# Storing the second half's normalized rows to memory, and scattering them later beside the first half's expert tiles

### What is the reference?

```python
x = x + L0_attn(layernorm(x))      # short convolutions, delta rule, 16 heads
x = x + L0_ffn(layernorm(x))       # the mixture of experts below
x = x + L1_attn(layernorm(x))      # state-space scan
x = x + L1_ffn(layernorm(x))       # fp6 block quantization, one matmul

# L0_ffn
topk_idx, topk_w = _gate(x, gate_w, gate_bias)          # 8 of 32 experts a token
g = einsum('th,eih->eti', x, expert_gate)
u = einsum('th,eih->eti', x, expert_up)
outs = einsum('eti,ehi->eth', silu(g) * u, expert_down)
final = (gathered(outs, topk_idx) * topk_w[:, :, None]).sum(1)
return final + shared_mlp(x)
```

### What was edited?

Blocks 0 to 7 are scattered as before. The normalized rows of blocks 8 to 15 are stored as they stand to a new scratch array `scr_xn`, by a DMA that ScalarE issues, and ScalarE's buffer is free when that store has landed. When all routing is done, GpSimd loads these blocks back, one block ahead, into a buffer of the second phase (`late`) and scatters them with two scatters under way. SyncE starts the first half's tiles when the scatters of the first half have landed, and waits for the others ahead of the second half's first tile. The zero stores that close the experts' parts in the second half's array move from the end of the first phase to between the first half's tile loads, one in four tiles. `idx` grows to hold all blocks, and `oh2` and `sum2` move to the memory of the second phase.

```diff
+    xns = nc.dram_tensor("scr_xn", [NB - HB, P, NC * D], F32, kind="Internal").ap()
...
-        idx = sb("idx", [P, 2, NC, TOPK], I32)
+        idx = sb("idx", [P, NB, NC, TOPK], I32)
...
+        late = sb("late", [P, 2, NC, D])
...
         # SyncE
-            def clear_ends(h):
-
+            def clear_end(h, e):
                 sp.wait_ge(s_ztab, h + 1)
-                for e in range(E):
-                    at = sp.value_load(ztab[0:1, h, e:e + 1], min_val=0, max_val=ROWS - TILE)
-                    sp.dma_start(xs[h][bass.ds(at, TILE), :].rearrange("(p r) d -> p (r d)", r=2), zeros[:])\
-                        .then_inc(s_zero, 16)
+                at = sp.value_load(ztab[0:1, h, e:e + 1], min_val=0, max_val=ROWS - TILE)
+                sp.dma_start(xs[h][bass.ds(at, TILE), :].rearrange("(p r) d -> p (r d)", r=2), zeros[:])\
+                    .then_inc(s_ends[h], 16)
...
                 if j == HB + 1:
-                    clear_ends(0)
-            clear_ends(1)
+                    for e in range(E):
+                        clear_end(0, e)
             sp.wait_ge(s_tab, HALVES)
-            sp.wait_ge(s_zero, 16 * 2 * HALVES * E)
-            for n in range(2):
-                sp.wait_ge(s_scat[n], 16 * NC * TOPK * NB // 2)
+            sp.wait_ge(s_zero, 16 * HALVES * E)
+            sp.wait_ge(s_ends[0], 16 * E)
+            for way in range(2):
+                sp.wait_ge(s_scat[way], SENT * HB)
...
             for t in range(NT):
+                if t == NTH:
+                    sp.wait_ge(s_ends[1], 16 * E)
+                    for way in range(2):
+                        sp.wait_ge(s_scat[way], SENT * NB)
                 load_tile(t)
+                if t % 4 == 3 and t < 4 * E:
+                    clear_end(1, t // 4)
...
         # GpSimd
-            for i in range(NB):
-                pool.wait_ge(s_idx, i + 1)
+            def scatter(i, rows, under_way):
                 for c in range(NC):
                     for k in range(TOPK):
-                        sent = i // 2 * NC * TOPK + c * TOPK + k
-                        if c or k:
-                            pool.wait_ge(s_scat[i % 2], 16 * sent)
-                        elif i:
-                            pool.wait_ge(s_scat[(i - 1) % 2], 16 * ((i - 1) // 2 + 1) * NC * TOPK)
+                        n = (NC * i + c) * TOPK + k
+                        landed = n - under_way
+                        if landed >= 0:
+                            pool.wait_ge(s_scat[landed % 2], 16 * (landed // 2 + 1))
                         nc.gpsimd.indirect_dma_start(
-                            xs[i // HB][:, :], bass.IndirectOffsetOnAxis(idx[:, i % 2, c, k:k + 1], 0),
-                            xn_r[:, i % 2, c, :], None).then_inc(s_scat[i % 2], 16)
+                            xs[i // HB][:, :], bass.IndirectOffsetOnAxis(idx[:, i, c, k:k + 1], 0),
+                            rows[:, c, :], None).then_inc(s_scat[n % 2], 16)
+
+            def load_rows(i):
+                nc.gpsimd.dma_start(late[:, i % 2].rearrange("p c d -> p (c d)"), xns[i - HB])\
+                    .then_inc(s_late[i % 2], 16)
+
+            for i in range(HB):
+                pool.wait_ge(s_idx, i + 1)
+                scatter(i, xn_r[:, i % NR], 1)
+            pool.wait_ge(s_idx, NB)
+            pool.wait_ge(s_tab, HALVES)
+            for way in range(2):
+                pool.wait_ge(s_xr[way], 16 * (NB - HB) // 2)
+            load_rows(HB)
+            for i in range(HB, NB):
+                for way in range(2):
+                    pool.wait_ge(s_scat[way], SENT * i)
+                if i + 1 < NB:
+                    load_rows(i + 1)
+                pool.wait_ge(s_late[i % 2], 16 * ((i - HB) // 2 + 1))
+                scatter(i, late[:, i % 2], 2)
...
         # ScalarE
             def route_rows(p):
-                if p >= 2:
-                    act.wait_ge(s_scat[p % 2], 16 * NC * TOPK * (p // 2))
-                rows("route", p, xn_r[:, p % 2], x_res)
+                if NR <= p < HB + NR:
+                    for way in range(2):
+                        act.wait_ge(s_scat[way], SENT * (p - NR + 1))
+                elif p >= NR:
+                    act.wait_ge(s_xr[p % 2], 16 * ((p - NR - HB) // 2 + 1))
+                rows("route", p, xn_r[:, p % NR], x_res)
+
+            def keep_rows(p):
+                act.wait_ge(s_xn["route"], p + 1)
+                act.dma_start(xns[p - HB], xn_r[:, p % NR].rearrange("p c d -> p (c d)")).then_inc(s_xr[p % 2], 16)
...
+                if Ps and p >= HB:
+                    keep_rows(p)
```

More of the change, by code:

```diff
@@ L84, in network_kernel @@
     HB = NB // HALVES
+    NR = 2
     CAP = B * T // HALVES + TILE
@@ L119, in network_kernel @@
         steps_y = sb("steps_y", [P, HALVES, E])
-        oh2 = sb("oh2", [P, NC, TOPK, E])
-        sum2 = sb("sum2", [P, NC, TOPK])
         ones_all = sb("ones_all", [P, P])
@@ L187, in network_kernel @@
         o_rs = sb1("o_rs", [P, NC * H])
-        xn_r = sb1("xn_r", [P, 2, NC, D])
+        xn_r = sb1("xn_r", [P, NR, NC, D])
         xT1 = sb1("xT1", [P, G, N])
@@ L219, in network_kernel @@
         y2 = sb("y2", [P, NY, 2, D])
+        oh2 = sb("oh2", [P, NC, TOPK, E])
+        sum2 = sb("sum2", [P, NC, TOPK])
+        late = sb("late", [P, 2, NC, D])
         NG = 6
@@ L293, in network_kernel @@
         s_scat = [sem(f"s_scat{n}") for n in range(2)]
+        s_xr = [sem(f"s_xr{n}") for n in range(2)]
+        s_late = [sem(f"s_late{n}") for n in range(2)]
         s_dA, s_dB, s_dP, s_dT = (sem(f"s_d{n}") for n in "ABPT")
@@ L298, in network_kernel @@
         s_zero = sem("s_zero")
+        s_ends = [sem(f"s_ends{h}") for h in range(HALVES)]
         s_xt = [sem(f"s_xt{n}") for n in range(NX)]
@@ L323, in network_kernel @@
         CHUNKS = NC * NB
+        SENT = 16 * NC * TOPK // 2
         block = ctx.enter_context(nc.Block())
@@ L468, in route_turn @@
                 pe.wait_ge(s_xn["route"], p + 1)
-                turn_rows("RT", p, xn_r[:, p % 2], g)
+                turn_rows("RT", p, xn_r[:, p % NR], g)
             def logits(p):
@@ L1555, in positions @@
                 st.wait(dve)
-                st.did(V.tensor_scalar(idx[:, p % 2], pos8[:, p], -1.0, None, ALU.add))
+                st.did(V.tensor_scalar(idx[:, p], pos8[:, p], -1.0, None, ALU.add))
                 st.did(V.tensor_tensor(oh1, posv[:].unsqueeze(2).broadcast_to([P, NC, TOPK, E]),
```

### What does the profiler show before the change?

One profiled execution on the slowest core, in us unless ns is written; L12 is line 12 of the kernel. 1 busy time (PEld: TensorE's weight loads), 2 busy tenths in 40 slices (PEclk: granted clock), 3 DMA queues, 4 the chain that ended last, 5 costly groups with the idle time before them and its releaser, 6 DMA issues.

```text
span 3720.8 us, 109753 instructions
## 1 busy us (share of the span) xinstructions
PE 2641.5 (71%) x46188; PEld 1990.6 (54%) x46188; DVE 2150.6 (58%) x4702; ACT 1565.5 (42%) x2625; POOL 1059.8 (28%) x1028
## 2 busy tenths in 40 slices
PE   4578877777776787764305999997898988743444
PEld 2345555545554555453204888885677777522222
DVE  4878888877887888772301222212454444676675
ACT  4455554544444454511102444444554545432231
POOL 0001333333332333323331000004434431366661
PEclk8778888888887788865657999998999999866766
DMA  6001111111114111111235999997788887433331
GB/s 238 8 9 39 58 59 58 57 51 55 60 61 147 60 60 52 48 55 50 87 114 176 305 305 303 305 317 243 248 278 269 274 273 242 128 93 96 99 90 35
DMA packets 240350, 511.79 MB, mean 138 GB/s; under 512 B 38771, under 2 KB 63861, under 8 KB 239733
## 3 DMA queue, kind: packets, MB, share of 16 engines
q1 hardware_dynamic: 133396, 270.32, 22.3%
q0 software_dynamic: 49152, 134.28, 11.6%
q10 hardware_dynamic: 57312, 100.16, 7.4%
HBM read 303.82 MB, written 200.80 MB: 136 GB/s over the span
## 4 chain that ended last, share of the span: by engine, by line
DMA 56%; PE 27%; issue 7%; DVE 5%; ACT 3%; POOL 1%; SPq 0%; ACTq 0%; POOLq 0%; DVEq 0%
DMA scr_xs<-xn_r,idx 41%; DMA yg<-scr_ys,idx_y 14%; PE ps L629 12%; PE ps L637 6%; PE ps L618 3%; DVE tmp L1426 1%; DVE tu L1429 1%; DVE conv L1356 1%; PE ps L706 1%; PE ps L377 1%; PE ps L669 1%; DMA out<-x 1%; POOL yg L869 1%; PE ps L688 1%; PE ps L364 0%
## 5 line engine op out<-in xcount | busy, mean ns | idle before, releaser
L851 POOL DMA_INDIRECT scr_xs<-xn_r,idx x512 | 536.2, 1047 | 1456.2 <-DMA scr_xs<-xn_r,idx 1113.5
L869 POOL DMA_INDIRECT yg<-scr_ys,idx_y x512 | 523.3, 1022 | 1129.2 <-DMA scr_ys<-y 576.7
L629 PE MATMUL ps<-xT,wr 128*128 128x256 f32 x2544 | 616.9, 386 | 0.0
L1721 DVE TENSOR_TENSOR h<-sg,ps 128x256 f32<-128x256 f32 x318 | 132.9, 419 | 823.7 <-ACT sg L1106 823.3
L629 PEld LDWEIGHTS ps<-xT,wr 128*128 128x128 f32 x2544 | 469.9, 194 | 61.7 <-issue 8.6
L1748 DVE SCALAR_TENSOR_TENSOR x<-yg,wsel,x 128x256 f32<-128x256 f32 x512 | 247.9, 485 | 230.2 <-DMA yg<-scr_ys,idx_y 211.8
L637 PE MATMUL ps<-wr,h 128*128 128x256 f32 x1272 | 334.3, 386 | 61.2 <-DVE h L1721 34.6
L914 ACT ACTIVATE xT<-ps 128x512 f32<-128x512 f32 x382 | 225.2, 594 | 207.8 <-PE ps L618 172.7
L618 PE MATMUL ps<-identity,xt 128*128 128x128 f32 x1272 | 196.0, 278 | 149.3 <-DMA xt<-scr_xs 149.3
L637 PEld LDWEIGHTS ps<-wr,h 128*128 128x128 f32 x1272 | 243.2, 193 | 102.2 <-DVE h L1721 37.0
L914 ACT ACTIVATE y<-ps 128x512 f32<-128x512 f32 x318 | 189.8, 597 | 205.3 <-PE ps L637 205.3
(11 more groups left out here) (244 smaller groups left out, 4248.5 us busy)
## 6 DMA issues: line engine op xcount, KB each, us to landing
wr<-in_wexp SPq DMA_DIRECT2D x318, 384.0 KB, 4.5
xt<-scr_xs SPq DMA_DIRECT2D x318, 256.0 KB, 4.3
scr_ys<-y ACTq DMA_DIRECT2D x318, 256.0 KB, 4.3
scr_xs<-zeros SPq DMA_DIRECT2D x128, 256.0 KB
x_in<-in_x SPq DMA_DIRECT2D x64, 128.0 KB
x_res<-in_x SPq DMA_DIRECT2D x64, 128.0 KB
scr_xs<-xn_r,idx POOLq DMA_INDIRECT x512, 2.7
scr_x<-x_res SPq DMA_DIRECT2D x16, 512.0 KB
```

The costliest lines, as they stand in the source:

```text
L629: last = pe.matmul(ps[:, bank, half * TILE:(half + 1) * TILE], wr[:, t % NW, at:at + EI], xT2[:, t % NH, k, :], start=k == 0, stop=k == G - 1)
L851: nc.gpsimd.indirect_dma_start(xs[i // HB][:, :], bass.IndirectOffsetOnAxis(idx[:, i % 2, c, k:k + 1], 0), xn_r[:, i % 2, c, :], None).the ...
L869: nc.gpsimd.indirect_dma_start(yg[:, n % NG, k, :], None, ys[h][:, :], bass.IndirectOffsetOnAxis(idx_y[:, i, c, k:k + 1], 0))\
```

### How fast was the old version?

| | |
|---|---|
| median of 3 runs | 3705.23 us (3702.59 to 3726.01) |
| the profiled execution's own time | 3722.77 us |
| its span | 3720.8 us |
| PE, PEld, DVE, ACT, POOL busy | 71%, 54%, 58%, 42%, 28% of the span |
| granted clock of TensorE, mean | 0.827 |
| DMA traffic | 511.79 MB, mean 138 GB/s |

### What was expected?

One-at-a-time stores bound the first phase, then GpSimd's 680 us of moved stores. Tiles start about 260 us earlier, the second half near 2415 to 2430 us instead of 2498: 3705 - 75 = 3630 us, between 3550 and 3730.

### Did it help?

Run time went down by 2.7%.

The kernel takes 3610.91 us (median of 8 runs, 3600.86 to 3625.05) against 3713.21 us before on the same chips: a ratio of 0.9726, 95% interval 0.9702 to 0.975, so 2.7% faster. The profiled execution's span is 3603.8 us.

A forecast was written before the change was run, and what follows sets the result against it.

The forecast's parts named there:

- The start of the tiles: End of the first phase: tables near 1735 us, so the first half's tiles start about 260 us earlier.
- the last three: Last three blocks of the first phase: less than the estimated 90 us each, since they lack whole stages.
- DMA as a bound of the next stretch: First half's tiles: 442 us tile traffic, 108 us stores, about 40 us zero stores and reloads; near 620 us at 0.95.
- GpSimd's own pace: Stores beside the first half's tiles: 2.55 us each, 655 us, plus 25 us of bubbles at block borders, 680 us.
- The way to a slower kernel: Moved stores land in 7 us or more on saturated DMA: 3.5 us each, 900 us, ending near 3845 us; slower 0.10.

### Why the total was right, and two of its steps were not

**What happened.** Before, the indirect stores of the first phase went one at a time, about 3.27 us each, and so 104.5 us for each block of 32; compute needs less (93 us a block on average where the stores don't hold it). The change takes 256 of the 512 stores off this path, and the first half's tiles start at 1737.6 us instead of 1995.1: 257.5 us won. It then makes the second half's tiles wait for these stores. The stretch from the first tile load to the first gather grows from 503.3 to 645.7 us, of which SyncE stands 126.2 us in one wait for the stores; most of the rest is the tiles' own pace, 3% slower beside them (2523 matmuls in 500 us, 2515 in 483 us before). From the first gather to the end it is 1222.4 us before and 1220.5 after. The remainder is the gain: 117 us of span, 102 us of median.

**The main cause is the depth, not the place.** Depth is how many stores are under way at a time, place the phase in which the second half's stores are made; the change alters both. The old path was long because each store waited for the landing of the one before. Two under way in the first phase, with nothing moved, brought the kernel before to 3465.85 us (ratio 0.9349, interval 0.9323 to 0.9375), against 3610.91 us (0.9726, 0.9702 to 0.975) for the change: the tiles then start as early (1732.9 us) and run undisturbed (503.5 us). The changed kernel with one store under way in the second phase took 3941.52 us in one run, slower than the 3707.86 us of the kernel before on the same chip, with TensorE idle for 461 us in one piece. So the move by itself loses, and the change wins because it came with a depth of two. The five kernels side by side, from their traces:

| stores of the second half | first tile load | to first gather | to the end | span |
|---|---|---|---|---|
| first phase, 1 under way (before) | 1995.1 | 503.3 | 1222.4 | 3720.8 |
| first phase, 2 under way | 1732.9 | 503.5 | 1216.4 | 3452.8 |
| second phase, 1 under way | 1746.0 | 973.5 | 1220.2 | 3939.7 |
| second phase, 2 under way (the change) | 1737.6 | 645.7 | 1220.5 | 3603.8 |
| second phase, 4 under way | 1732.6 | 531.3 | 1222.2 | 3486.1 |

**Step by step**, against a forecast of 3630 us:

- *The start of the tiles* was forecast near 1735 us, by taking ScalarE's 14.4 us of waiting for a buffer off each block's 104.5 us and shortening the last blocks. It is 1737.6 us. The last rows come 113 us earlier (1704.6 instead of 1817.9), and from these to the first tile load it is 33 us instead of 177, since no stores are left to drain. So the mechanism was right, but that the hit is so close is luck: the last rows had been forecast near 1650 us (1704.6 measured), since a block was put at 90 us and took 94, and the last three were cut shorter than they were; the way from the last rows to the first tile was put at 85 us and took 33. Two errors of some 50 us cancelled.
- *DMA as a bound of the next stretch* (tile traffic of 442 us plus 108 for the stores and 40 for the rest, near 620 us) was wrong, though it was not the term that set the forecast. A busy share of 0.92 was read as nearly full. With 173 of the 256 stores beside them the first half's tiles took 500 us at 358 GB/s and a share of 1.00. With four under way all the stores went beside the tiles, and the stretch from the first tile load to the first gather took 531 us, with DMA at 387 and 396 GB/s in two windows of 100 us and 495 and 511 tile matmuls there, where an undisturbed one has 530. So the added busy times of the DMA engines were no bound here. That the second half's first load came 624 us behind the first half's, close to this 620, is chance: DMA stood at a share of 0.27 in the last 112 us of it.
- *GpSimd's own pace* was forecast as 2.55 us a store and 680 us in all; the second half's first load comes 624 us behind the first half's (2361.3 - 1737.6). The term was mis-sized because it took one price for all stores. With the pauses between blocks the forecast is 2.66 us a store (680 / 256). Beside the tiles a store took 2.89 us, so more, for 173 of them; the 83 that were left when the tiles had ended took 1.40 us each. The sum had no such second part, and the two errors, about 40 us too little and 105 too much, partly cancel.
- *The way to a slower kernel*, landings of 7 us or more and 900 us of stores, didn't come: the median landing beside the tiles was 5.3 us, the longest 8.1. Nor is a store split into 128 packets, as that step had it: before the change the software queue moved 49,152 packets for 1,024 transfers, 48 each.
- *What the forecast left out* is that depth could be had without the move. It priced the change as one thing, and so couldn't say which half of it paid.

**Why the landing sets the pace.** In the changed kernel GpSimd is busy for about 1 us a store, and for the rest waits for the store two before it. The landing took 2.4 us in the median when the tiles' traffic had stopped, and beside the tiles 5.2, 5.3 and 5.9 us with one, two and four stores under way. So the landing grows little with the depth, and the price of a store falls with it: 91 stores in 494 us, 173 in 500, 254 in 436, or 5.43, 2.89 and 1.72 us each, 1.9 and 3.2 times less for twice and four times the depth. The Trainium skill, "DMA: Bandwidth & Descriptors", section "Anatomy of one DMA — SWDGE (gpsimd) path", says that a transfer issued by GpSimd has a fixed part of about 2.0 us, mostly the receipt of the last write, and adds its bytes over 436 GB/s; an estimate for 128 KB by that is 2.3 us, and the 2.4 us of the undisturbed stores agree. The same page of the Trainium skill, section "SWDGE vs HWDGE vs iDMA", says that each DMA engine takes turns between its queues; that the landing doubles beside the tiles' loads is in line with it, but no run here separated that from a slower memory.

### What carries over to other kernels?

When a chain of small DMAs sets the end, first ask whether it is long for their size or for a wait on each landing: a queue with a DMA share of 0.16 on the critical path is waiting, not moving. Put a second one under way, each on a semaphore of its own, before moving the work elsewhere; a move to a busier stretch lengthens each landing, here from a median of 2.7 us in the first phase to 5.3 us beside the tiles, and needs more depth to pay. And split a stretch at its marks (first load, first gather, end): where the last part is nearly equal in all variants (here 1216 to 1222 us), the whole question lies in the first two.

### What did the runs show of the hardware?

A busy share of DMA near 1 was no ceiling. One core's traffic went from 304 GB/s at 0.92 to 358 at 1.00 (over 500 us) and 396 at 1.03 (over 100 us), while the tiles lost between 3% and 7% of their pace. The landing of a 128 KB indirect store depended on what else used DMA (a median of 2.4 us alone, 5.2 to 5.9 us beside the tiles, a few plain loads counted in) far more than on how many stores were under way (one to four).
